# The store of gathered tiles moves from eight steps ahead to five, and the zeros of unwritten tiles move to the routing stage

### Which function is being tuned?

```python
# x: 4 x 512 tokens of 512; 16 experts of width 352, 4 per token; shared width 704
x = x + tanh(g_xattn[0]) * attention(layernorm(x), ...)
z = layernorm(x)
shared = (silu(z @ W1s.T) * (z @ W3s.T)) @ W2s.T
probs = softmax(z @ Wg.T)
topk_w, sel = top_k(probs, 4)                  # combine[token, expert] = weight or 0
h = silu(einsum('td,efd->etf', z, W1)) * einsum('td,efd->etf', z, W3)
routed = einsum('etf,edf->td', h * combine.T[:, :, None], W2)
x = x + tanh(g_ffn[0]) * (shared + routed)
```

### What does the change do?

The constants and the store of a tile change in the expert stage; the buffers of tiles 4 to 7, their gathers and the zeros change in the routing stage.

```diff
-REST = TILES_MAX - T * TOPK // P
 AHEAD = 2 * QUAD
+TILES_MIN = T * TOPK // P
+STORED = QUAD + 1
@@ routing stage
+        zeros = over("zeros", [P, D // 2], F32)
-        first_xg = [over(f"first_xg{t}", [P, D], F32) for t in range(AHEAD)]
+        first_xg = [over(f"first_xg{t}", [P, D], F32) for t in range(QUAD)]
@@ routing stage, SyncE
             for i in range(IT):
                 sh.load(sp, 1, i)
+            sp.wait_ge(zeros_made, 1)
+            for half in range(2):
+                sp.dma_start(rest_d[:, :, half * (D // 2):(half + 1) * (D // 2)],
+                             zeros[:].unsqueeze(1).broadcast_to([P, TILES_MAX - TILES_MIN, D // 2])).then_inc(rest_out, 16)
...
-            for t in range(QUAD, AHEAD):
-                store(t)
+            store(QUAD)
             for k in range(IT, 2 * IT):
                 sums(k)
+            sp.wait_ge(rest_out, 32)
@@ routing stage, GpSimd
             for t in range(AHEAD):
+                if t == QUAD:
+                    pool.wait_ge(sh.u_ready, 2 * SC)
                 if t >= QUAD:
                     pool.wait_ge(keep["bounced"][t - QUAD], 16)
-                pool.indirect_dma_start(first_xg[t][:], None, mem["xn2"], bass.IndirectOffsetOnAxis(
+                pool.indirect_dma_start((first_xg if t < QUAD else later.xg)[t % QUAD][:], None, mem["xn2"], bass.IndirectOffsetOnAxis(
                     ap=keep["index"][:, t:t + 1], axis=0)).then_inc(keep["gathered"][t % QUAD], 16)
             pool.wait_ge(sh.t_free, 2 * IT)
             pool.wait_ge(scheduled, 1)
-            for v in range(QUAD):
-                pool.wait_ge(keep["bounced"][v], 32)
             load_expert(pool, later.w_raw, WE, io, 1, keep["w_in"])
@@ expert stage, SyncE
-            sp.wait_ge(pool_made, 1)
             last = number(sp, 0, "last", E // QUAD - 1, TILES_MAX // QUAD - 1)
-            with sp.Fori(0, REST) as t:
-                sp.dma_start(y_d[last * QUAD + QUAD + t], zeros[:]).then_inc(rest_out, 16)
 
             def turn_about(t, v):
                 sp.wait_ge(x_turned, t + 1)
                 sp.wait_ge(bounced[v], (t - v + 2 * QUAD) * 4)
                 load_sides(sp, mem, later, t + QUAD, v, loaded[v])
-                sp.wait_ge(gathered[v], (t - v + 3 * QUAD) * 4)
-                bounce(sp, mem, xg[v], t + AHEAD).then_inc(bounced[v], 16)
+                u = (v + STORED) % QUAD
+                sp.wait_ge(gathered[u], (t + STORED - u + QUAD) * 4)
+                bounce(sp, mem, xg[u], t + STORED).then_inc(bounced[u], 16)
...
-            sp.wait_ge(rest_out, REST * 16)
@@ expert stage, GpSimd
-            pool.memset(zeros[:], 0.0).then_inc(pool_made, 1)
...
-                if later_than(t, QUAD - 1):
-                    pool.wait_ge(bounced[v], (t - v + 2 * QUAD) * 4)
+                pool.wait_ge(bounced[v], (t - v + 2 * QUAD) * 4)
```

More of the change, by code:

```diff
@@ L1072, in routing_phase @@
         step = sem("dve_step")
+        zeros_made, rest_out = sem("zeros_made"), sem("rest_out")
         block = c.enter_context(nc.Block())
+        rest_d = mem["y"][TILES_MIN * P:].rearrange("(t p) d -> p t d", p=P)
         x2_d = mem["x2"].rearrange("(n p) d -> n p d", p=P)
@@ L1101, in store @@
                 sp.wait_ge(keep["gathered"][t % QUAD], (t // QUAD + 1) * 16)
-                bounce(sp, mem, first_xg[t], t).then_inc(keep["bounced"][t % QUAD], 16)
+                bounce(sp, mem, (first_xg if t < QUAD else later.xg)[t % QUAD], t).then_inc(keep["bounced"][t % QUAD], 16)
             for t in range(QUAD):
@@ L1117, in _ @@
             load_down(pool, later.d_hi, io, hi_in["down"])
+            pool.memset(zeros[:], 0.0).then_inc(zeros_made, 1)
             pool.memset(upto[:], -1.0).then_inc(made, 1)
@@ L1363, in expert_phase @@
         column = [sb(f"column{v}", [P, 1], I32) for v in range(QUAD)]
-        zeros = sb("zeros", [P, D], F32)
         assert sb.at <= nc.sbuf_usable_end, sb.at
@@ L1374, in expert_phase @@
         w_in, w_ready = keep["w_in"], keep["first_ready"]
-        pool_made, rest_out = sem("pool_made"), sem("rest_out")
+        pool_made = sem("pool_made")
         block = c.enter_context(nc.Block())
@@ L1440, in step @@
             def step(t, v):
-                if later_than(t, QUAD - 1):
-                    pool.wait_ge(bounced[v], (t - v + 2 * QUAD) * 4)
+                pool.wait_ge(bounced[v], (t - v + 2 * QUAD) * 4)
                 pool.tensor_copy(column[v][:], keep["index"][:, t + AHEAD:t + AHEAD + 1] if isinstance(t, int)
                                  else keep["index"][:, bass.ds(t + AHEAD, 1)]).then_inc(pool_made, 1)
-                pool.wait_ge(pool_made, t + 2)
+                pool.wait_ge(pool_made, t + 1)
                 hold(nc, nc.gpsimd, keep)
@@ L1474, in _ @@
                 pool.wait_ge(loaded[v], last * 64 + 128)
-                pool.wait_ge(bounced[v], last * 16 + 48)
+                pool.wait_ge(bounced[v], last * 16 + (48 if v < STORED - QUAD else 32))
         @block.scalar
@@ L1614, in combining_phase @@
         x2_d = mem["x2"].rearrange("(n p) d -> n p d", p=P)
-        y_d = mem["y"][0:TILES_MAX * P]
+        y_d = mem["y"]
         order = [tile for n in range(2) for tile in
@@ L1715, in program @@
     mem = {k: nc.dram_tensor(k + "_dram", shape, F32, kind="Internal").ap() for k, shape in (
-        ("x2", [T, D]), ("xn2", [T, D]), ("bounce", [(TILES_MAX + AHEAD) * P, D]), ("base", [T, D]), ("y", [(TILES_MAX + REST) * P, D]))}
+        ("x2", [T, D]), ("xn2", [T, D]), ("bounce", [(TILES_MAX + AHEAD) * P, D]), ("base", [T, D]), ("y", [TILES_MAX * P, D]))}
     keep = persistent(nc)
```

### Where does the old version spend its time?

One profiled execution on the slowest core, in us unless ns is written; L12 is line 12 of the kernel. 1 busy time (PEld: TensorE's weight loads), 2 busy tenths in 40 slices (PEclk: granted clock), 3 DMA queues, 4 the chain that ended last, 5 costly groups with the idle time before them and its releaser, 6 DMA issues. The chain is left out here.

```text
span 1226.2 us, 19512 instructions
## 1 busy us (share of the span) xinstructions
PE 1099.1 (90%) x5378; PEld 925.3 (75%) x5379; DVE 538.1 (44%) x944; ACT 276.4 (23%) x576; POOL 581.4 (47%) x762
## 2 busy tenths in 40 slices
PE   4999999999999688997998899889779989958997
PEld 3888788878878466776987889778668878856675
DVE  2343373463434559653433333333223333324857
ACT  1221131122121021012332223223223222221210
POOL 5621020101102254117766767776668786816762
PEclk9999999999999788998998999889889899978999
DMA  9312211320215160447676665556666666666684
GB/s 359 156 70 103 103 69 68 124 81 26 111 34 214 69 225 9 136 145 276 221 243 218 206 213 181 185 179 217 200 195 209 221 219 219 210 194 232 192 288 154
DMA packets 105761, 207.73 MB, mean 169 GB/s; under 512 B 12704, under 2 KB 51616, under 8 KB 99504
## 3 DMA queue, kind: packets, MB, share of 16 engines
q1 hardware_dynamic: 77664, 96.73, 23.2%
q0 software_dynamic: 17616, 91.04, 22.2%
q10 hardware_dynamic: 10368, 18.88, 4.1%
HBM read 147.88 MB, written 58.72 MB: 168 GB/s over the span
## 5 line engine op out<-in xcount | busy, mean ns | idle before, releaser
L88 PE MATMUL c_ps_u<-expert_hi,xT_hi 128*128 x576 | 194.8, 338 | 8.7 <-DVE xT_lo L1522 7.1
L88 PE MATMUL c_ps_u<-expert_hi,xT_lo 128*128 x576 | 187.5, 325 | 0.0
L88 PE MATMUL c_ps_u<-expert_lo,xT_hi 128*128 x576 | 187.0, 325 | 0.0
L996 POOL TENSOR_TENSOR expert_lo<-expert_raw,expert_hi (+1 forms) x144 | 183.9, 1311 | 0.0
L88 PE MATMUL c_ps_y<-expert_hi,hT_hi 128*128 (+1 forms) x216 | 92.7, 429 | 63.2 <-DVE hT_lo L1527 62.9
L88 PEld LDWEIGHTS c_ps_u<-expert_hi,xT_hi 128*128 128x128 f32 x576 | 110.5, 192 | 10.1 <-issue 9.4
L88 PEld LDWEIGHTS c_ps_u<-expert_lo,xT_hi 128*128 128x128 f32 x576 | 110.9, 193 | 0.0
L88 PEld LDWEIGHTS c_ps_u<-expert_hi,xT_lo 128*128 128x128 f32 x576 | 110.1, 191 | 0.0
L1517 DVE STREAM_TRANSPOSE xT<-xs 128x512 f32<-128x512 f32 x73 | 51.5, 705 | 129.7 <-DMA xs<-bounce_dram 125.0
L88 PEld LDWEIGHTS c_ps_y<-expert_hi,hT_hi 128*128 128x128 f32 (+1 forms) x216 | 43.9, 203 | 74.5 <-issue 67.4
L990 POOL CAST expert_hi<-expert_raw (+1 forms) x144 | 82.5, 617 | 19.1 <-issue 19.1
(11 more groups left out here) (262 smaller groups left out, 2446.3 us busy)
## 6 DMA issues: line engine op xcount, KB each, us to landing
expert_raw<-we POOLq DMA_DIRECT2D x15, 1920.0 KB, 8.2
xs<-bounce_dram SPq DMA_DIRECT2D x304, 64.0 KB, 2.7
y_dram<-y ACTq DMA_DIRECT2D x72, 256.0 KB, 3.0
bounce_dram<-xg SPq DMA_DIRECT2D x72, 256.0 KB, 3.3
ctxT_hi<-ctxT POOLq DMA_DIRECT2D x4, 1024.0 KB, 7.5
ctxT_raw<-ctxT SPq DMA_DIRECT2D x4, 1024.0 KB, 5.6
ctx_raw<-ctx SPq DMA_DIRECT2D x4, 1024.0 KB, 4.8
r_t<-x SPq DMA_DIRECT2D x4, 1024.0 KB, 5.2
```

Of the source, the lines that this page charges most:

```text
L88: last = pe.matmul(out, a[i], b[j], start=(n == 0), stop=(n == 3 * len(pairs) - 1))
L996: last = eng.tensor_tensor(lo, raw, hi, ALU.subtract)
```

### How long did it take before?

| what | value |
|---|---|
| time, median of 3 runs | 1230.09 us (1223.6 to 1231.54) |
| the profiled execution's own time | 1228.1 us |
| its span in the profile | 1226.2 us |
| granted TensorE clock, mean over the span | 0.949 |
| TensorE busy | 1099.1 us, 90% |
| GpSimd busy | 581.4 us, 47% |
| VectorE busy | 538.1 us, 44% |
| expert stage, from VectorE's first turn to TensorE's first transpose of the combining stage | 558.7 to 1106.9 us |

### What did the forecast say?

The prediction took TensorE as the expert stage's limit, about 455 us for 72 tiles, with GpSimd's cycle near it. 1230 minus 63 of waits, minus about 22 of clock, plus 7 gives 1152 us, range 1136 to 1184.

### Faster or slower?

Change in run time: -0.65%.

The changed kernel takes 1222.61 us (median of 20 runs) against 1231.1 us for the kernel before in the same sessions: ratio 0.9935, 95% interval 0.9921 to 0.9948, some 8 us faster. The profiled execution took 1219.6 us with a span of 1217.7 us. (One of the 20 runs, 1264.4 us at a granted clock of 0.83, is left out of the ratio.)

What follows compares the result with a forecast made beforehand.

Steps and rivals of the forecast that it cites:

- the term for GpSimd: Expert stage: GpSimd's load 12.2 us and split 16.7 us make 29 us an expert, against 28 us of TensorE.
- two or three waits of a few us: Expert stage, runs of four-tile experts: TensorE's waits for split weights come back, 5 to 10 us together.
- the waits for h would go: Expert stage: storing tile t+5 spares SyncE the wait for a split, so TensorE's 63 us of waits go.
- the clock would rise: Expert stage: with the stalls gone, most of the clock's loss goes too, about 22 us.
- the link between stalls and clock: Expert stage: stalls drop the clock, granted 0.91 over 900 to 1000 us, perhaps 25 to 30 us in all.
- The way to the other side: Expert stage: GpSimd, tied to VectorE through the store, splits late; TensorE waits for weights instead: about 1232 us, no separate chance.
- The zeros: Around 475 us: 4 MB of zeros leave while the DMA is at 9 GB/s, and cost nothing.
- their absence frees the queue: Start of the expert stage: without the zeros the queue is free; no size given.

### Why was the prediction wrong?

The forecast was 1152 us, 63 us of waits and 22 us of slow clock removed and 7 us given back. Measured: 1222.6 us.

**The main cause of the small gain** is GpSimd's cycle, which set the expert stage before and after, and which the change hardly touches. It is 17 us of split and then a gap, from the issue of the next load to the first cast of the next split, of 17.3 us (before) or 16.9 us (after), 34 us an expert, against 28.7 us of TensorE. In each gap GpSimd stood still for some 6 us (86.8 us over 14 gaps) while its loop's code was loaded again; packets of the instruction queue lie in these very times. Moving that loop by 16 instructions, and nothing else, took the changed kernel from 1222.6 to 1185.2 us and the kernel before from 1231 to 1176 us, and the packets of the instruction queue from 95 to 16 and 15. A split shortened by 6 us an expert, with the code where it was, took them to 1178 and 1159 us. Neither gave all of its time back: waits of GpSimd for stores took the place of part of it. With the cycle as it was, the change moved TensorE's lack from one place to another: 62.9 us of waits for h became 51.8 us of waits for split weights and 12 us more at the end of the stage.

**The step that failed** is the term for GpSimd, "load 12.2 us and split 16.7 us, 29 us an expert", and with it "two or three waits of a few us". The 12.2 us were one gap, read from one pair of rows and taken for the time of a load. In the kernel before they are the shortest of 14 gaps: those with four gathers took 12.2 to 18.4 us, those with five 16.7 to 21.9 us. A load itself landed in 7.8 to 9.4 us. So 29 us should have been 34 us, and 34 us over 14 cycles is some 480 us; with the tiles ahead of the first of these loads and behind the last split that is the stage almost as it was. (The 28 us that the forecast set beside it are 28.7 us by its own 6.37 us a tile, so even at 29 us GpSimd would have been the slower of the two.) The waits for split weights that came back were 51.8 us in 10 pieces, not 5 to 10 us.

**That the waits for h would go** was right: 62.9 us became 2.3 us, because the loads of a tile no longer stand behind a store that waits for GpSimd. Right about the mechanism, wrong about its worth: it was where the shortage showed, not what made it.

**That the clock would rise** by 22 us' worth did not come, since TensorE stood still for as long as before (67.2 and 69.0 us): the mean granted clock is 0.949 in both profiles, and 0.91 in the window from 900 to 1,000 us in both. With GpSimd's loop 16 instructions later TensorE had hardly a stall in that window (99.28 us busy) and the clock was 0.98, which fits the link between stalls and clock that the forecast drew.

**The way to the other side**, that the later store would hold GpSimd until TensorE waits for weights as long as it had for h, named the new wait, but with another cause. In the changed kernel GpSimd waits only 6.9 us for stores in its gaps. The hold by the store is real once GpSimd is quick. With the shorter split GpSimd's waits for stores in the gaps are 50.8 us in the changed kernel (1178 us) and 9.9 us in the one before (1159 us); with the code moved they are 48.1 and 39.4 us, and the difference is 9 us. A likely part of it is that each step of SyncE now loads the tile stored one step earlier: it waits for that store to land, 153.7 us in the changed kernel, 276.7 us in the changed kernel with the shorter split, and not at all before. No run takes this wait away alone.

**The zeros** were forecast to cost nothing in the routing stage, and that was right: moved alone they give a ratio of 0.9995 (0.9974 to 1.0017). That their absence frees the queue matters only with the nearer store. The store change alone is slower (1236.0 us, ratio 1.0048), since GpSimd then waits 21.1 us in its first gap for stores behind 16 issues of zeros. Together the parts give 0.9935.

**What the forecast left out** is the end of the stage. The timeline of SyncE after, its last store and the first load of the next stage:

```profile
1084.43 0.37 SPq L1348 DMA_DIRECT2D bounce_dram<-xg  x1
1097.22 2.01 SPq L1633 DMA_DIRECT2D total<-x_dram  x4
```

The next stage begins 12.8 us after that store, and 13.4 us after the last store before. But before, TensorE was still at work for nearly all of that time; after, it had finished at 1083.5 us and waited 13.8 us. No byte moves from 1088 to 1097 us. What fills those 9 us stays open. From the last store to the next stage it was 13.3 us with GpSimd's loop 16 instructions later, and 6.7 and 6.3 us in the two runs in which 1.44 MB or 32 KB of each expert's weights were also copied. All three have the reloading of the loop's code out of the way, so that alone does not explain it.

### What carries over to other kernels?

A wait names the engine that came last, and the engine that sets the pace may stand two links behind it: before counting a wait as gain, compute the cycle of every engine in the loop from one landmark to the same landmark in the next pass, over all passes and not from one. Idle time with no releaser in a loop of an engine is worth a question of its own; look at the instruction queue's packets and shift the loop by a few instructions ahead of it. Measure a change again when the limit beside it has been taken away: this one helps by 0.65% while GpSimd is slow, and costs 9 us with the code moved and 19 us with the shorter split.

### What did the runs show of the hardware that was not expected?

Where a loop lies in an engine's program was worth 3.1% of the changed kernel (1222.6 to 1185.2 us) and 4.5% of the kernel before (1231 to 1176 us). GpSimd's loop of some 300 instructions, begun 16 instructions later, needed 79 fewer packets in the instruction queue (95 to 16, 0.78 to 0.12 MB, about 8.2 KB each) and lost some 84 to 88 us of standing still. Most of it, in the changed kernel, was one stall of 5.5 to 7.3 us at the first step of a pass, or of about 3 us at the third step where a split had ended the pass before. The last instruction packet of a stall started 1.7 to 2.4 us before GpSimd went on. Whether the weights in flight make it longer was not tried.

The Trainium skill, page "Runtime: NRT & Kernel Launch", section "Instruction fetch mechanics", says that most engines hold two lines of 256 instructions, 16 KiB each, and that a taken branch to a place outside them forces a fetch by DMA before the engine goes on. The trace agrees: packets of the instruction queue lie in the stalls, and moving the loop took both away. A loop of some 300 instructions can lie in two such lines or reach into a third; where the lines begin in this program, no run shows. The page also calls the fetch mostly hidden in straight code. Here the copies of steps 1 to 3, which stand ahead of the loop, showed no such idle time; the first entry into the loop cost 0.3 us (2.7 us with the code moved), against 3 to 9 us in the later gaps of the changed kernel.
